# Scales of two normalisations: part of the work to VectorE, the rest in two halves on GpSimd

### Which function is being tuned?

```python
for l in range(3):
    scores = leaky(si[:, :, None] + sj[:, None, :] + attn_b[l])      # slope 0.2
    attn = softmax(where(mask, scores, -inf))
    h = layernorm(x + attn @ x, g1[l], beta1[l])                     # first normalisation
    ff = gelu(h @ W1[l] + b1[l]) @ W2[l] + b2[l]
    x = layernorm(h + ff, g2[l], beta2[l])                           # second normalisation
y = layernorm(x_in + x)                                              # third normalisation
```

### Which lines change?

A new function `deviations` on VectorE adds epsilon to the variances and negates the means, each for eight columns at once, and counts `eps_done` twice for each step. It stands between `low(4)`, `aggregate1` and `low(5)`. GpSimd's `scales` takes the power and the shift of the first normalisation's four columns, then those of the second's, and still counts `norm_step` four times. `normalise1` waits for the first two of these counts from unit 3 on. The first three units' own scales (`first_scales`) and the third normalisation stay as they were.

```diff
             def scales(e, mix=True, close=True):
 
+                pool.wait_ge(eps_done, 2 * (e - 2))
                 if mix:
-                    pool.wait_ge(moments1_done, G * e + G)
                     hold(pool, z1_done, G * e)
+                var, rstd, nmean, shift = (scratch[:, i, 0:G] for i in range(4))
+                pool.tensor_tensor(rstd, var, minus_half[:, 0:G], ALU.pow).then_inc(norm_step, 1)
+                pool.wait_ge(norm_step, 4 * e + 1)
+                pool.tensor_tensor(shift, nmean, rstd, ALU.mult).then_inc(norm_step, 1)
                 if close:
-                    pool.wait_ge(moments2_done, G * (e - 3) + G + 1)
                     hold(pool, z2_done, G * (e - 3) + 1)
-                inverse_deviations(moments[:, :, :, 1].rearrange("p i b -> p (i b)"),
-                                   moments[:, :, :, 0].rearrange("p i b -> p (i b)"), scratch, minus_half[:, :],
-                                   norm_step, 4 * e)
+                var, rstd, nmean, shift = (scratch[:, i, G:2 * G] for i in range(4))
+                pool.tensor_tensor(rstd, var, minus_half[:, 0:G], ALU.pow).then_inc(norm_step, 1)
+                pool.wait_ge(norm_step, 4 * e + 3)
+                pool.tensor_tensor(shift, nmean, rstd, ALU.mult).then_inc(norm_step, 1)
...
             def normalise1(u):
-                act.wait_ge(norm_step, 4 * u + 4)
+                act.wait_ge(norm_step, 4 * u + 4 if isinstance(u, int) and u < 3 else 4 * u + 2)
...
+            def deviations(e, mix, close):
+
+                if mix:
+                    dve.wait_ge(moments1_done, G * e + G)
+                if close:
+                    dve.wait_ge(moments2_done, G * (e - 3) + G + 1)
+                for i, (scalar, op, column) in enumerate(((EPS, ALU.add, 1), (-1.0, ALU.mult, 0))):
+                    dve.tensor_scalar(scratch[:, 2 * i, :].rearrange("p (i b) -> p i b", i=2), moments[:, :, :, column],
+                                      scalar, None, op).then_inc(eps_done, 1)
...
                 low(4)
                 if mix:
                     aggregate1(t + 2)
+                if mix or close:
+                    deviations(t + 2, mix, close)
                 low(5)
```

More of the change, by code:

```diff
@@ L192, in gnn_layers_resnorm_kernel @@
         norm_step = sem("norm_step")
+        eps_done = sem("eps_done")
         z1_done = sem("z1_done")
```

### Where does the old version spend its time?

How to read it: one execution, slowest core, us unless ns; L and a number is a source line. 1 busy time by engine, 2 the same in 40 slices (tenths; PEclk the granted TensorE clock), 3 DMA queues, 4 the chain that set the end, 5 groups by cost and what they waited for, 6 DMA issues and landing times.

```text
span 1239.4 us, 27390 instructions
## 1 busy us (share of the span) xinstructions
PE 1183.8 (96%) x7697; PEld 1064.9 (86%) x7697; DVE 1056.8 (85%) x2971; ACT 1074.8 (87%) x1919; POOL 803.6 (65%) x658
## 2 busy tenths in 40 slices
PE   2799999999999999999999999999999999999994
PEld 1589899989988988899899989988998888888884
DVE  6888889898988888888888888887999989999655
ACT  3789999999999989999999999998998888988771
POOL 4657777776565446645654554464588878887986
PEclk9899999999999999999999999999999999999997
DMA  7464442322222334223322221253224333333321
GB/s 219 142 197 156 134 148 94 94 92 89 77 73 66 127 130 142 98 85 87 98 73 86 70 67 55 73 190 94 81 92 120 105 99 102 118 93 114 104 84 52
DMA packets 120032, 130.72 MB, mean 105 GB/s; under 512 B 13944, under 2 KB 98204, under 8 KB 119964
## 3 DMA queue, kind: packets, MB, share of 16 engines
q1 hardware_dynamic: 118220, 127.55, 33.0%
q10 hardware_dynamic: 1744, 2.36, 0.6%
HBM read 83.51 MB, written 46.37 MB: 105 GB/s over the span
## 4 chain that ended last, share of the span: by engine, by line
PE 67%; POOL 7%; DMA 6%; issue 6%; DVE 5%; ACT 5%; SPq 2%; POOLq 0%; DVEq 0%; ACTq 0%
PE ps_hid L1368 21%; PE ps_mlp L1411 10%; PE ps_mlp L1416 10%; PE ps_hid L1372 10%; PE ps_mlp L1412 10%; PE ps_mix L1300 4%; DMA blocked<-masks 3%; DMA sj_parts<-sj_blocks 2%; POOL w_raw L637 2%; POOL scratch L600 2%; DMA X<-in_x_dram 1%; DVE neg_scores L989 1%; PE ps_scores L1322 1%; SPq L417 1%; DVE dot_junk L930 1%
## 5 line engine op out<-in xcount | busy, mean ns | idle before, releaser
L1411 PE MATMUL ps_mlp<-w_hi,act_hi 128*128 128x256 f32 x1536 | 372.4, 282 | 0.0
L1412 PE MATMUL ps_mlp<-w_lo,act_hi 128*128 128x256 f32 x1536 | 368.0, 279 | 0.0
L1095 DVE TENSOR_TENSOR act_lo<-ps_hid,act_hi 128x512 fp32r<-128x512 f32 x384 | 262.1, 683 | 112.9 <-ACT act_hi L832 111.3
L829 ACT ACTIVATE ps_hid<-ps_hid,cols 128x512 f32<-128x512 f32 x384 | 253.8, 661 | 60.4 <-PE ps_hid L1372 35.8
L1412 PEld LDWEIGHTS ps_mlp<-w_lo,act_hi 128*128 128x128 f32 x1536 | 288.8, 188 | 2.2
L1411 PEld LDWEIGHTS ps_mlp<-w_hi,act_hi 128*128 128x128 f32 x1536 | 288.8, 188 | 2.1
L321 POOL TENSOR_TENSOR X<-X,g_rows 128x1024 f32 (+1 forms) x46 | 115.2, 2505 | 213.1 <-ACT X L778 213.1
L1368 PE MATMUL ps_hid<-ht_hi,w_hi 128*128 128x512 f32 x764 | 243.4, 400 | 5.4 <-DVE act_lo L1095 5.4
L1372 PE MATMUL ps_hid<-ht_lo,w_hi 128*128 128x512 f32 x764 | 240.6, 397 | 1.3 <-DVE ht_lo L1087 1.2
L832 ACT ACTIVATE act_hi<-ps_hid 128x512 fp32r<-128x512 f32 x384 | 230.2, 600 | 12.1
L1368 PE MATMUL ps_hid<-ht_hi,w_lo 128*128 128x512 f32 x764 | 240.3, 396 | 0.0
(11 more groups left out here) (93 smaller groups left out, 1895.4 us busy)
## 6 DMA issues: line engine op xcount, KB each, us to landing
z_parts<-res SPq DMA_DIRECT2D x47, 512.0 KB, 2.6
zt_raw<-z_parts SPq DMA_DIRECT2D x188, 128.0 KB, 3.0
sj_rows<-sj_parts SPq DMA_DIRECT2D x46, 256.0 KB, 5.4
blocked<-masks SPq DMA_DIRECT2D x32, 256.0 KB, 5.7
w_raw<-in_x_dram SPq DMA_DIRECT2D x15, 512.0 KB, 5.9
out_dram<-w_raw SPq DMA_DIRECT2D x15, 512.0 KB, 3.3
w_raw<-in_L_gnn_W_dram SPq DMA_DIRECT2D x4, 1024.0 KB, 10.6
X<-in_x_dram SPq DMA_DIRECT2D x4, 1024.0 KB, 7.2
```

The costliest lines, as they stand in the source:

```text
L829: act.activation(ps_hid[c % 3][:, :], ps_hid[c % 3][:, :], ACT.Gelu, bias=col(b1_cols, u, c)).then_inc(gelu_done, 1)
L1095: dve.tensor_tensor(act_lo[:, c, :], ps_hid[c % 3][:, :], act_hi[:, c, :].bitcast(F32), ALU.subtract).then_inc(act_lo_done, 1)
L1411: pe.matmul(dst, act_hi[:, c, tok], w2_hi[:, c, :], start=(c == 0), stop=False)
L1412: pe.matmul(dst, act_hi[:, c, tok], w2_lo[:, c, :], start=False, stop=False)
```

### How fast was the old version?

| what | value |
|---|---|
| median of three runs | 1243.69 us (1243.37 to 1243.91) |
| the profiled execution's own time | 1241.16 us |
| its span in the trace | 1239.4 us |
| TensorE (PE) busy | 1183.8 us, 96% |
| VectorE (DVE) busy | 1056.8 us, 85% |
| ScalarE (ACT) busy | 1074.8 us, 87% |
| GpSimd (POOL) busy | 803.6 us, 65% |

### What was expected?

TensorE was taken to pace the first two layers, and mostly the masks' load the last. VectorE steps (+2.0 us) less scales steps (1.5 us), tail zero, were given as about +0.4 us: 1244.0 us, range 1240.5 to 1247.5.

### What happened to the run time?

Change in run time: +0.18%.

The changed kernel takes 1245.94 us (median of 22 runs, 1244.54 to 1248.07) against 1243.71 us for the kernel before (22 runs). The ratio is 1.0018 with a 95% interval of 1.0011 to 1.0024: slower by about 2.2 us.

The account below looks back on a forecast made before the run.

Parts of the forecast that it names:

- VectorE's wait for the masks: Last layer: VectorE idles until the masks' load (6.14 us) ends, which hides its two added operations in most steps.
- the first two layers are TensorE's alone: First two layers: TensorE is always busy, so a microsecond on GpSimd or VectorE doesn't show while buffers stay ahead.
- the scales of the first normalisation come about 1.0 us sooner: Moments to first normalisation: two short VectorE operations and a 1.06 us power replace two additions and a 1.67 us power.
- the last layer's steps hang on the load of the masks: Last layer, most steps: waits run through output store, queued loads and masks' load (6.14 us); scales finish before that.
- the terms of the sum for single steps: Last layer: an estimated four steps pass through VectorE, +0.5 us each; one or two through the scales, -1 us each.
- GpSimd's two powers of four columns: GpSimd, each step: two powers cost 2.12 us against 1.67 us, while 0.5 us of additions leaves; little change.
- the price of VectorE's two operations: VectorE, each step: two operations added, estimated at up to 0.3 us each from a similar one of four columns.
- The sum as written: Whole kernel: +2.0 us from VectorE steps less 1.5 us from scales steps, given as about +0.4 us.
- The rival that was named: Last layer paced by VectorE: 0.6 us in each of 13 steps adds 8 us, 1251.5 us; slower by over 0.2%: 0.19.
- The tail: From 1224.04 us: GpSimd's scales shorten by some tenths, VectorE's operations delay the third normalisation by as much: zero.

### Why was the prediction right in its range and small in its sum?

The main cause of the 2.2 us is that, in the last layer, VectorE's first added operation doesn't run beside GpSimd's multiplication with g1, which takes 2.4 us. It was held in eleven steps, in nine of them for 1.5 to 1.9 us in place of 0.17 us. The three low parts behind it (the remainders that VectorE makes of TensorE's operands) came late for TensorE, which waited 5.2 us for them in the perceptron's second product, where it hadn't waited in that layer before. Its earlier waits for low parts in the first product, 2.7 us, were gone, so about 2.5 us more are left. With the operations at the same place but as reductions (without the epsilon), which aren't held (149 to 164 ns throughout), the time was 0.9995 (0.9986 to 1.0005) of the kernel before, where the change had 1.0018 (1.0011 to 1.0024). With the change in the last layer alone, on one chip, the median was 1242.61 us with additions, which are held, and 1240.98 us with reductions, which aren't. So the hold is worth 1.6 us there by the medians and 2.1 by the means; with all layers changed it is 2.0 us by the medians and 2.9 by the ratios, each to the kernel before.

The forecast of 1244.0 us was 1.9 us short of the measured 1245.94 us, within its range of 3.5 us to either side. That the time fell within it is owed to the width of the range and in part to luck: the hold, worth 1.6 to 2.9 us by these runs, was in no term of the sum. What the prediction had named as hiding the added operations, VectorE's wait for the masks, hid a part of the hold as well.

Point by point:

- That the first two layers are TensorE's alone, and that a microsecond on another engine doesn't show there, held for ordinary steps: 24.29 us each before and after. In the two steps that load the next layer's weights the traces show 0.7 and 0.9 us more, which the prediction hadn't considered; timed runs didn't confirm it, and the reason is open.
- That the scales of the first normalisation come about 1.0 us sooner was right. (By its own price of up to 0.3 us for each of VectorE's two operations it would have been an estimated 0.55 us; the pair took 0.24 us where it was free.) In nearly every step of the last layer ScalarE began to normalise 2.9 us after the end of GpSimd's multiplication before the change and 1.9 us after it in the changed kernel.
- That this gains little, as the last layer's steps hang on the load of the masks, was right: ScalarE's wait for the scales fell by 8.4 us from 900 to 1165 us, and its wait for the row minima, which come after the masks, rose by 8.2 us. In the changed kernel the hold had a part in that; with reductions, not held, VectorE's wait for the masks was 10.4 us, against 7.3 us before the change. The rest of the change, without the hold, is worth 0.6 us less than before by the ratio, with anything from 1.7 us less to 0.6 us more in its interval. So the terms of the sum for single steps, 0.5 us more in four and 1 us less in one or two, were never measured each by itself.
- That GpSimd's two powers of four columns cost little more than one of eight was right: 1.02 and 1.01 us against 1.67 us. With the additions of the last layer put back on GpSimd and the two powers kept, the time was 1.0006 (0.9997 to 1.0015) of before.
- The step that was mis-sized is the price of VectorE's two operations: up to 0.3 us each, hidden by the wait for the masks in most steps and worth 0.5 us in four. The first of them took 1.5 to 1.9 us in nine steps. The wait for the masks did hide a part, as the prediction had it, and was nearly used up by it: 7.3 us before, 1.2 us after, of some 14 us of hold in all. The price had been read from an addition on four columns, 0.31 us on average from 850 us on. In the trace before, that addition takes 0.18 to 0.19 us in most steps of the first two layers, and 0.33 to 0.34 us in nine of the last layer, each time with GpSimd's scaling of 128x256 under way. That it was longer there was a sign that such an operation and GpSimd disturb each other, and the prediction took the average as a price.
- The sum as written, 2.0 less 1.5 us, is 0.5 us and not 0.4; this changes nothing.
- The rival that was named, VectorE as the pace of the last layer, had the right engine and layer, but neither the mechanism nor the amount: 8 us were feared from mere work, and 2.2 us came from holds of one operation.
- The tail was put at zero; from the last unit's second product to the end it is 0.3 us longer in the traces, with one GpSimd power at 1.92 us there in place of 1.02 us. This is a difference of two single traces.

The Trainium skill has the mechanism on its page "SBUF — State Buffer", section "Who interferes with whom": VectorE's second pair of ports is also GpSimd's only one, an operation of the `tensor_scalar` kind can take both pairs, and then whichever of the two engines comes second is blocked for the whole of the other's instruction; `tensor_reduce` never contends on trn2. The traces agree: 1.74 us for the pair of additions that began inside the multiplication, 0.23 us for the pair of reductions at the same place. The ports themselves are the page's statement; no run shows them.

What stays open: one unused addition at the same place in the kernel before was held in the same way (median 1.5 us) and made TensorE wait 4.0 us, but that kernel took only 1.0006 (0.9997 to 1.0015) of the time before. So the hold seems to cost less in the old order than in the new; the intervals overlap, and no run shows why it would.

### What carries over to other kernels?

When work moves to VectorE from GpSimd, ask not only how long the operation takes but what GpSimd will be doing at that moment. Here an operation of 0.17 us took up to 1.87 us beside a GpSimd instruction of 2.4 us. Look for instances of the same operation whose length depends on the stage (the maximum beside the median), and pick a form that isn't held, or a place where no GpSimd instruction runs, as in this kernel's first two layers. Before an operation moves to such a place, find out who needs its result: moving the two operations three low parts later, in the last layer, made this kernel 19 us slower than before the change.

### What did the runs show of the hardware?

A VectorE addition of a constant over eight columns took 0.16 to 0.17 us where no GpSimd instruction ran beside it and up to 1.87 us when it met a GpSimd multiplication of 128x1024, ending with that multiplication each time. A reduction of the same eight columns took 0.15 to 0.16 us at the same place. The time spent held stands in the profile as busy time of the VectorE operation, not as a wait: in the window from 1000 to 1150 us VectorE looks 10 us busier, though the six pairs in it would take 1.4 us if none were held. On GpSimd the power of four columns took 1.02 us and that of eight 1.67 us, so halving the columns doesn't halve the time.
